# Three edits to the order of copies, turns and output matmuls around windowed attention in an eight-core transformer block

## The chip, the cores and the metric

The kernel runs on the 8 cores of one Trainium2 chip. Every core runs the same program on its own inputs: batch 0 or 1, and one quarter of the 1024 tokens as its share of the output. The metric is the device time of the slowest core in microseconds (us). A core has five engines: PE (TensorE, matmuls), DVE (VectorE), ACT (ScalarE), POOL (GpSimd) and SP (SyncE, which here only issues transfers). They meet through semaphores alone.

## What is computed

The reference runs four residual layers over x of 2 x 1024 x 128: windowed attention with a relative term, a gated feed-forward, a linear attention, and the feed-forward again. The change lies in the first:

```python
q = (x @ W_q).reshape(b, t, H, D)          # H = 16 heads, D = 64
k = (x @ W_k).reshape(b, t, H, D)
v = (x @ W_v).reshape(b, t, H, D)
content_logits = jnp.einsum('bthd,bThd->bhtT', q + content_bias, k)
rel_keys = enc[idx] @ W_rel + b_rel
relative_logits = jnp.einsum('bthd,Ttd->bhtT', q + relative_bias, rel_keys)
attn = (content_logits + relative_logits) * (1.0 / jnp.sqrt(jnp.float32(HID)))
band = (jnp.abs(i[:, None] - i[None, :]) <= WINDOW // 2)      # 16 tokens each way
p = jax.nn.softmax(attn + -INF * (1.0 - band), axis=-1)
out = jnp.einsum('bhtT,bThd->bthd', p, v).reshape(b, t, HID)
return out @ W_o + b_o
```

Behind it the feed-forward computes `r * (relu(xk @ W_k.T) ** 2 @ W_v.T)` with `r = sigmoid(xr @ W_r.T)`.

## The kernel before

The program is written engine by engine, one block of instructions for each, and every engine runs its block strictly in the order of the source. There is no scheduler: what a `for` loop or an `if` puts first, runs first.

The 1024 tokens are taken in two chunks (c = 0 and 1) of 512 (CH), each of 4 blocks of 128. The 16 heads are taken in 8 pairs (p). In the text n = 8 c + p numbers the pairs through both chunks. For one pair the work passes through the engines like this:

- PE `proj` (L654, L658): queries into PSUM bank 0, keys into banks 1 and 2. ACT `evac_proj` (L1052, L1056) copies them out. PE does this 5 pairs ahead in chunk 0 and 2 pairs ahead in chunk 1.
- PE `scores` (L675) into bank 5 or 6. DVE adds the relative term (L1339) and takes the maximum (L1343), POOL subtracts it (L452, `sub_max`), ACT exponentiates (L1063, `exp_s`), DVE sums (L1348) and inverts (L1351), POOL multiplies (L457, `norm`).
- PE `turn_probs` (L689) transposes the pair's probabilities, four matmuls, into a PSUM bank, as a rule bank 7. ACT `evac_probs` (L1067) copies them to `pt`. PE turns pair p - 3 after the scores of pair p.

W_v and W_o are folded into one matrix per head, `wvo`. PE computes it in two halves (`value_weights`, L698) behind the scores of pairs 4 and 6 of chunk 0, into banks 3 and 4; ACT copies each half in two instructions (`evac_value_weights`, L1072). `relative` (L623) computes relative terms for the later blocks, and DVE takes them out (L1288); relative(5) waits for the last wvo copies, relative(7) for DVE's second evacuation.

When a chunk's pairs are done, `weigh_values(c, v)` (L711) multiplies the inputs of a window by the probabilities, in 8 steps v: steps 0 to 3 are the four blocks with the first 8 heads, steps 4 to 7 the same blocks with the other 8. ACT and DVE copy the even and odd heads of each step (L1077, L1356; the semaphores `ze_ev` and `zo_ev` count them). Then `values_out(c, k)` (L721) sums 16 matmuls, one for each head, with `wvo` into the output of block k, in the bank that Y_BANKS names (bank 7 for blocks 0 and 1 of chunk 1). In chunk 1 the last three pairs are turned between the first steps, and `turn_mid(0)` (L770), `project(0)` (L780) and `turn_keys(0)` (L788) of the following layers stand between the outputs.

A PSUM bank that one engine has filled is free again when its copy is done. `pt_ev` counts the copies to `pt`, `q_ev` and `k_ev` those of the queries and keys, `norm_done` the normalised pairs, `s_added` the additions on DVE. A turn waits for its pair's `norm_done` and for its bank: `pt_ev >= n` when bank 7 was used by the pair before, `pt_ev >= n - 1` behind a pair that went to another bank, and `k_ev` of all pairs for a turn into bank 2.

A matmul of 32-bit numbers is two records in the trace, so a head of `values_out` is two records and 16 heads are 32; the scores of one pair are 32 records.

Of the kernel before, what the change touches and what calls it, by code (L numbers as in the profile page):

```python
# [21 lines left out]
H, D = 16, 64  # L22
NP_ = H // 2
CH = 512
CB = CH // P
NC = NT // CH
# [27 lines left out]
FOLD_AT = (4, 6)  # L54
STEP_BANKS = ((5, 0), (0, 5))
Y_BANKS = (4, 7, 7, 4)
TURN_BANKS = {NP_ - 3: 2, NC * NP_ - 2: 2}
WARM_START = (9, 7)
WARM_TAIL = (6, 2, 12, 4, 3)
WARM_DEN = (3, 3)  # L60
# [90 lines left out]
def need(eng, semaphore, n):  # L151

    if n > 0:
        eng.wait_ge(semaphore, n)


def program(nc, ins, out_dram, xn_dram, rel_dram, rotated_dram):
    ctx = ExitStack()
    with ctx:
# [172 lines left out]
        NS = len(STEPS)  # L332
# [253 lines left out]
        def _(pe):  # L586
            t = nc.tensor
# [91 lines left out]
            def turn_probs(c, p):  # L679
                n = c * NP_ + p  # L680
                t.wait_ge(norm_done, n + 1)
                if n - 1 in TURN_BANKS:
                    t.wait_ge(pt_ev, n - 1)
                elif n in TURN_BANKS:
                    t.wait_ge(k_ev, (c + 1) * NP_)
                else:
                    need(t, pt_ev, n)
                for k in range(CB):
                    mm = t.transpose(ps[:, TURN_BANKS.get(n, 7), k * P:(k + 1) * P], pr_bufs[n % 3][:, k].rearrange("p h w -> p (h w)"), ident[:])  # L689
                mm.then_inc(pt_ps, 1)  # L690
# [23 lines left out]
                mm.then_inc(pv_ps, 1)  # L714

            def values_out(c, k, heads=range(H)):
                n = c * NS + CB + k + 1
                t.wait_ge(ze_ev, n)
                t.wait_ge(zo_ev, n)
                for h in heads:  # L720
                    mm = t.matmul(ps[:, Y_BANKS[c * 2 + k // 2], (k % 2) * P:(k % 2 + 1) * P], zh[:, h, k * P:(k + 1) * P], wvo[:, h, :],  # L721
                                  start=(h == 0), stop=(h == H - 1))
                if k % 2 and heads[-1] == H - 1:
                    mm.then_inc(y_ps, 1)
# [82 lines left out]
            for c in range(NC):  # L807
# [53 lines left out]
                    turn_probs(c, NP_ - 2)  # L861
                weigh_values(c, 3)
                if c == 1:
                    turn_probs(c, NP_ - 1)
                t.wait_ge(pt_ev, (c + 1) * NP_)
                weigh_values(c, 4)
                weigh_values(c, 5)
                if c == 1:
                    turn_mid(0)
                values_out(c, 0)  # L870
                if c == 1:
                    project(0)
                weigh_values(c, 6)
# [139 lines left out]
        def _(act):  # L1013
# [51 lines left out]
            def evac_probs(c, p):  # L1065
                a.wait_ge(pt_ps, c * NP_ + p + 1)
                a.copy(pt[:, p, :], ps[:, TURN_BANKS.get(c * NP_ + p, 7), :]).then_inc(pt_ev, 1)  # L1067

            def evac_value_weights(k):
                a.wait_ge(wvo_ps, k + 1)  # L1070
                for par in range(2):
                    a.copy(wvo[:, HH * k + par:HH * (k + 1):2, :], ps[:, 3 + par, :].rearrange("p (h e) -> p h e", e=E)).then_inc(wvo_ev, 1)  # L1072
# [62 lines left out]
            for c in range(NC):  # L1135
                if c == 1:
                    rstd_of(0, f_mv, f_ln, f_rstd)
                for p in range(NP_ + 1):
                    if (c, p) == (1, NP_):
                        evac_even(c, 1)  # L1140
                    if p >= 1:
                        exp_s(c, p - 1)
                    if c == 0 and p in FOLD_AT:
                        evac_value_weights(FOLD_AT.index(p))
                    if (c, p) == (1, 4):
                        sigmoid(0)
                    if p + AHEAD[c] < NP_:
                        evac_proj(c, p + AHEAD[c])
                    if p >= 3:
                        evac_probs(c, p - 3)  # L1150
                    if (c, p) == (1, NP_ - 1):
                        evac_even(c, 0)
                    if c == 1:
                        if p == 1:
                            turned(0)
                        if p == 2:
                            softplus(0)
                            relu_square(0)
                        if p == 6:
                            rstd_of(0, b_mv, b_ln, b_rstd)  # L1160
                if c == 0:
                    evac_probs(c, NP_ - 2)
                    evac_proj(1, 0)
                    evac_probs(c, NP_ - 1)
                    evac_proj(1, 1)
                    for v in range(NS):
                        evac_even(c, v)
                else:
                    evac_probs(c, NP_ - 2)
                    evac_even(c, 2)  # L1170
                    evac_even(c, 3)
                    evac_probs(c, NP_ - 1)
                    evac_even(c, 4)
                    turned_mid(0)
                    evac_even(c, 5)
                    exp_neg(0)
                    evac_even(c, 6)
                    keep_keys(0)
                    rstd_of(1, f_mv, f_ln, f_rstd)
                    evac_even(c, NS - 1)  # L1180
                    turned(1)
                    softplus(1)
                    relu_square(1)
# [425 lines left out]
```

## Time and profile before

| | |
|---|---|
| median of 3 runs | 230.34 us (229.94 to 258.28) |
| the profiled execution | 232.59 us |
| span of its slowest core (core 1) | 230.8 us |
| spans of the eight cores | 227.3 to 230.8 us |
| PE busy on core 1 | 216.9 us (94%), 2020 matmul records |
| PE weight loads | 146.5 us (63%) |
| DVE busy | 156.0 us (68%) |
| ACT busy | 134.7 us (58%) |
| POOL busy | 102.1 us (44%) |
| data queue | 12672 packets, 15.46 MB |
| instruction queue of 16 packets | 0.26 MB |

The profile is one execution, shown for one core: busy time for each engine, and rows for groups of instructions. PE is busy in 94% of the span, but its records overlap, since matmuls are pipelined; where it waits, a row says for how long and for whom. "issue" as a releaser means that the engine waited for nothing that the profile shows. The records' ends are modelled on PE, so the distance from one start to the next is the better measure of what a group of matmuls costs. Pairs 0 to 7 are worked on from 27 to 59 us, the outputs of the first chunk until 83 us, pairs 8 to 15 until 116 us, and the outputs of the second chunk with the feed-forward until 141 us; the linear attention takes most of the rest.

### The profile page before, as it was taken

How to read it: one execution, taken by the hardware profiler on the slowest of the kernel's cores; microseconds unless marked ns; L12 is line 12 of the kernel's file. 1: busy time of each engine (PE TensorE's matmuls, PEld its weight loads, DVE VectorE, ACT ScalarE, POOL GpSimd, SP SyncE). 2: the span in 40 equal slices, each digit the busy share in tenths (PEclk: the TensorE clock that was granted, in tenths of full speed). 3: DMA queues.
4: the chain of work that ended last, by engine and by line, in shares of the span. 5: the costliest groups of instructions: out<-in, count | busy, mean ns of one | idle time of the engine just before them, and what ended most of it. 6: DMA issues, size and time to landing. Idle time of an engine off the chain costs nothing.

```text
span 230.8 us, 5043 instructions; the slowest of 8 cores (227.3 to 230.8 us)
## 1 busy us (share of the span) xinstructions
PE 216.9 (94%) x2020; PEld 146.5 (63%) x2020; DVE 156.0 (68%) x270; ACT 134.7 (58%) x228; POOL 102.1 (44%) x130
## 2 busy tenths in 40 slices
PE   7979999699999999999989997988999999999993
PEld 3565567477799976676889995753444444444752
DVE  5672679766341158889853636969999898998433
ACT  2415577636731129998752242428999798898212
POOL 4102149948539305464700820084999996020000
PEclk9999999889999999999999999999999999999998
DMA  6959599915599100000000000000050000000000
GB/s 121 265 180 235 123 275 319 183 27 186 110 221 196 31 0 3 0 3 0 4 0 3 0 3 0 1 0 3 23 161 25 0 4 0 3 0 0 3 0 23
DMA packets 12694, 15.77 MB, mean 68 GB/s; under 512 B 864, under 2 KB 9600, under 8 KB 12288
## 3 DMA queue, kind: packets, MB, share of 16 engines
q1 hardware_dynamic: 12672, 15.46, 27.5%
q8 instruction: 16, 0.26, 0.5%
q14 instruction: 6, 0.05, 0.1%
HBM read 12.49 MB, written 2.97 MB: 67 GB/s over the span
## 4 chain that ended last, share of the span: by engine, by line
PE 64%; ACT 16%; DVE 8%; POOL 3%; DMA 3%; issue 3%; SPq 1%; DVEq 0%; ACTq 0%
PE ps L721 13%; PE ps L711 7%; PE ps L960 6%; ACT arena L1207 6%; PE ps L658 6%; ACT arena L1212 6%; PE ps L654 6%; PE ps L921 5%; PE ps L675 5%; DMA x_tok<-in_x 3%; PE ps L623 3%; PE ps L689 3%; PE ps L592 2%; PE ps L967 2%; ACT kt L1056 1%
## 5 line engine op out<-in xcount | busy, mean ns | idle before, releaser
L1557 DVE RECIPROCAL arena<-ps 128x257 f32<-128x257 f32 x32 | 54.5, 1753 | 4.0 <-PE ps L921 4.0
L960 PE MATMUL ps<-arena,pt 128*64 128x257 f32 x256 | 34.6, 392 | 0.0
L452 POOL TENSOR_TENSOR sm<-sm,mx 128x512 f32<-128x512 f32 x16 | 16.7, 1044 | 32.3 <-DVE mx L1343 32.2
L721 PE MATMUL ps<-wvo,arena 128*128 128x128 f32 x256 | 30.6, 277 | 0.0
L721 PEld LDWEIGHTS ps<-wvo,arena 128*128 128x128 f32 x256 | 29.4, 192 | 0.7
L1207 ACT ACTIVATE arena<-ps 128x771 f32<-128x771 f32 x32 | 26.0, 813 | 5.3 <-PE ps L921 5.3
L1212 ACT ACTIVATE arena<-arena 128x771 f32<-128x771 f32 x32 | 27.1, 846 | 0.8
L960 PEld LDWEIGHTS ps<-arena,pt 128*64 128x64 f32 x256 | 15.6, 136 | 15.0 <-issue 9.7
L921 PE MATMUL ps<-xw,kbuf 32*128 32x257 f32 x256 | 22.9, 427 | 1.5 <-ACT arena L1207 1.4
L447 POOL TENSOR_TENSOR rm<-rm,mask 128x512 f32<-128x512 f32 x12 | 13.5, 1148 | 22.2 <-DMA rm<-relative 22.2
L1356 DVE COPY arena<-ps 128x512 f32<-128x512 f32 x16 | 10.9, 686 | 18.0 <-PE ps L711 18.0
L921 PEld LDWEIGHTS ps<-xw,kbuf 32*128 32x128 f32 x256 | 10.0, 183 | 14.0 <-ACT arena L1207 10.7
L711 PE MATMUL ps<-pt,xw 64*128 64x128 f32 x256 | 17.7, 282 | 1.0 <-ACT pt L1067 0.7
L658 PEld LDWEIGHTS ps<-xT,band 128*128 128x128 f32 x64 | 11.7, 190 | 10.6 <-issue 4.5
L654 PE MATMUL ps<-xT,band 128*128 128x512 f32 x32 | 17.5, 628 | 0.8 <-ACT xT L1038 0.8
L481 POOL TENSOR_TENSOR pt<-late 128x512 f32<-128x512 f32 (+2 forms) x24 | 17.8, 772 | 0.5 <-POOL late L474 0.2
L658 PE MATMUL ps<-xT,band 128*128 128x272 f32 x64 | 17.7, 399 | 0.1
L711 PEld LDWEIGHTS ps<-pt,xw 64*128 64x128 f32 x256 | 15.4, 187 | 3.3 <-issue 1.7
L1077 ACT COPY arena<-ps 128x512 f32<-128x512 f32 x16 | 9.4, 586 | 12.5 <-PE ps L711 12.5
L468 POOL TENSOR_TENSOR late<-kbuf,rest_in 128x256 f32<-128x256 f32 (+1 forms) x3 | 2.7, 907 | 27.7 <-DVE kbuf L1463 27.7
L1339 DVE TENSOR_TENSOR sm<-ps,rm 128x512 f32<-128x512 f32 x16 | 10.8, 678 | 6.1 <-PE ps L675 6.1
L1056 ACT COPY kt<-ps 64x544 f32<-64x544 f32 x22 | 13.3, 606 | 2.4 <-PE ps L658 2.1
(192 smaller groups left out, 362.2 us busy)
## 6 DMA issues: line engine op xcount, KB each, us to landing
rm<-relative SPq DMA_DIRECT2D x12, 256.0 KB, 7.0
xw<-normalised SPq DMA_DIRECT2D x4, 512.0 KB, 10.6
relative<-fbuf SPq DMA_DIRECT2D x6, 264.0 KB, 2.6
rest_in<-in_rest SPq DMA_DIRECT2D x1, 1543.5 KB, 15.0
band<-in_band SPq DMA_DIRECT2D x1, 1028.0 KB, 9.7
xw<-rotated SPq DMA_DIRECT2D x8, 128.5 KB, 2.6
rm<-relative SPq DMA_DIRECT2D x8, 128.0 KB, 3.6
arena<-in_value SPq DMA_DIRECT2D x1, 1024.0 KB, 11.0
```

The source lines that it names most:

```text
L452: g.tensor_tensor(sm[:, n % 2], sm[:, n % 2], over_window, ALU.subtract).then_inc(sub_done, 1)
L481: ins_ = g.tensor_tensor(wf[:, quad % 2, r, first:first + n], rk[:, first:first + n, at].unsqueeze(3).broadcast_to([P, n, DB, DB]), v_tok[ ...
L654: t.matmul(ps[:, 0, :], wq[:, p * P:(p + 1) * P], xT[:, HALO + c * CH:HALO + (c + 1) * CH], start=True, stop=True).then_inc(q_ps, 1)
L658: mm = t.matmul(ps[:, 1 + k, 0:KH], wk[:, p * P:(p + 1) * P], xT[:, c * CH + k * KH:c * CH + (k + 1) * KH], start=True, stop=True)
L711: mm = t.matmul(ps[:, STEP_BANKS[c][v % 2] + par, w * P:(w + 1) * P].rearrange("p (g t) -> p g t", t=SUB), xwin[rows, c, win, :], pt[rows, ...
L721: mm = t.matmul(ps[:, Y_BANKS[c * 2 + k // 2], (k % 2) * P:(k % 2 + 1) * P], zh[:, h, k * P:(k + 1) * P], wvo[:, h, :], start=(h == 0), st ...
L921: mm = t.matmul(ps[:, bank, 0:NQ], kT[rows, jb * P:(jb + 1) * P], mq[rows, quad, :], start=True, stop=True)
L960: mm = t.matmul(ps[h * D:(h + 1) * D, Z_BANKS[pair], 0:NQ], wf[:, quad % 2, r, jb].rearrange("p a d -> p (a d)"), r_buf[:, jb, r, :], star ...
L1056: ins_ = a.copy(kt_bufs[buf][rows, par, :].rearrange("p (a t) -> p a t", a=2), ps[rows, 1:3, 0:KH])
L1207: a.activation(r_buf[:, jb, 0:ACT_ROWS, :], ps[:, ACT_BANK:ACT_BANK + ACT_ROWS, 0:NQ], ACT.Ln).then_inc(ln_done, 1)
L1212: a.activation(v, v, ACT.Exp, scale=-1.0).then_inc(r_act, 1)
L1557: d.reciprocal(r_buf[:, s % BLK, ACT_ROWS, :], ps[:, DVE_BANKS[s % 2], 0:NQ]).then_inc(r_dve, 1)
```

## The change

Three edits.

1. ACT, chunk 0: at p = 4 and p = 6 `evac_value_weights` is moved behind `evac_proj` and `evac_probs`.
2. TURN_BANKS gets two more entries. n = 11 (pair 3 of chunk 1) is turned into bank 0 in place of 7 and waits for `q_ev` of all 16 pairs. n = 15 (the last) is turned into bank 2 in place of 7, as n = 14 is already, and so waits for the copy of n = 14. n = 12 now waits for the copy of n = 10 only.
3. PE, chunk 1: `values_out(1, 0)`, 16 heads at once before, is split. Heads 0 and 1 stand before the turn of n = 15, heads 2 to 7 after it and before the wait for the last copy to `pt`, heads 8 to 15 where all 16 stood. A part of `values_out` that holds heads of the first half only waits for the step of that half alone. Before heads 0 and 1 PE waits for the copy of n = 13, which leaves bank 7.

```diff
-TURN_BANKS = {NP_ - 3: 2, NC * NP_ - 2: 2}
+TURN_BANKS = {NP_ - 3: 2, NC * NP_ - 5: 0, NC * NP_ - 2: 2, NC * NP_ - 1: 2}
@@ turn_probs
                 t.wait_ge(norm_done, n + 1)
-                if n - 1 in TURN_BANKS:
+                if n in TURN_BANKS and TURN_BANKS.get(n - 1) != TURN_BANKS[n]:
+                    t.wait_ge(k_ev if TURN_BANKS[n] else q_ev, (c + 1) * NP_)
+                elif n not in TURN_BANKS and n - 1 in TURN_BANKS:
                     t.wait_ge(pt_ev, n - 1)
-                elif n in TURN_BANKS:
-                    t.wait_ge(k_ev, (c + 1) * NP_)
                 else:
                     need(t, pt_ev, n)
@@ values_out
-                n = c * NS + CB + k + 1
+                n = c * NS + CB * (heads[-1] >= NP_) + k + 1
@@ PE, behind the pairs
                 weigh_values(c, 3)
                 if c == 1:
+                    t.wait_ge(pt_ev, NC * NP_ - 2)
+                    values_out(c, 0, range(2))
                     turn_probs(c, NP_ - 1)
+                    values_out(c, 0, range(2, NP_))
                 t.wait_ge(pt_ev, (c + 1) * NP_)
                 weigh_values(c, 4)
                 weigh_values(c, 5)
                 if c == 1:
                     turn_mid(0)
-                values_out(c, 0)
+                values_out(c, 0, range(NP_ if c else 0, H))
@@ ACT, in the loop over the pairs
                     if p >= 1:
                         exp_s(c, p - 1)
-                    if c == 0 and p in FOLD_AT:
-                        evac_value_weights(FOLD_AT.index(p))
                     if (c, p) == (1, 4):
                         sigmoid(0)
                     if p + AHEAD[c] < NP_:
                         evac_proj(c, p + AHEAD[c])
                     if p >= 3:
                         evac_probs(c, p - 3)
+                    if c == 0 and p in FOLD_AT:
+                        evac_value_weights(FOLD_AT.index(p))
```

On ACT, at pairs 4 to 6 of chunk 0, the order before is this. A row is an instruction or a run of equal ones (output <- input, shape, count); `pr` and `x` hold exponentials, `pt` turned pairs, `wvo` the folded weights. The kernel's line numbers grow by 3 with the change.

```order
L1063 ACTIVATE pr<-sm 128x512
L1072 COPY wvo<-ps 128x4x128 x2
L1067 COPY pt<-ps 128x512
L1063 ACTIVATE pr<-sm 128x512
L1067 COPY pt<-ps 128x512
L1063 ACTIVATE x<-sm 128x512
L1072 COPY wvo<-ps 128x4x128 x2
L1067 COPY pt<-ps 128x512
```

And with the change, on the same stretch of ACT:

```order
L1066 ACTIVATE pr<-sm 128x512
L1070 COPY pt<-ps 128x512
L1075 COPY wvo<-ps 128x4x128 x2
L1066 ACTIVATE pr<-sm 128x512
L1070 COPY pt<-ps 128x512
L1066 ACTIVATE x<-sm 128x512
L1070 COPY pt<-ps 128x512
L1075 COPY wvo<-ps 128x4x128 x2
```

Both times the two copies to `wvo` have moved behind one copy to `pt`; the exponentials keep their places.

On PE, at the end of chunk 1's pairs, the difference is this, from the turn of n = 14 (L689, with `x`) on. L711 is `weigh_values`, L721 `values_out`, L770 `turn_mid`, L780 `project`.

```order
 L689 MATMUL ps<-ident,x 128x128 x4
 L711 MATMUL ps<-pt,xw 128x128 x8
-L689 MATMUL ps<-ident,pr 128x128 x4
+L721 MATMUL ps<-wvo,arena 128x128 x2
+L689 MATMUL ps<-ident,pr 128x128 x4
+L721 MATMUL ps<-wvo,arena 128x128 x6
 L711 MATMUL ps<-pt,xw 128x128 x16
 L770 MATMUL ps<-ident,fbuf 128x128 x4
-L721 MATMUL ps<-wvo,arena 128x128 x16
+L721 MATMUL ps<-wvo,arena 128x128 x8
 L780 MATMUL ps<-rest_in,x 128x128 x8
```

Two heads have moved before the last turn and six behind it, ahead of steps 4 and 5; eight are left in the old place. The turn of n = 11 keeps its place; only its bank and its wait differ.

## Rows read from the trace of the kernel before

**Rows 1.** Cores: us from first to last instruction, mean granted TensorE clock.
```profile
core 0: 227.7 us, clock 0.999
core 1: 230.8 us, clock 0.989
...
core 4: 228.9 us, clock 1.000
```

**Rows 2.** All engines in order of time, core 0: start us, us, instructions [idle before].
```profile
40.33 1.04 POOL L457 TENSOR_TENSOR x<-x,rtot 128x512 f32<-128x512 f32 x1
...
42.69 0.63 PE L689 MATMUL ps<-ident,x 128*128 128x128 f32 x4 [1.60 <-ACT pt L1067]
43.24 1.08 PE L675 MATMUL ps<-kt,qt 128*32 128x128 f32 x32
...
44.26 1.16 PE L698 MATMUL ps<-arena 64*128 64x128 f32 x16
...
44.50 0.69 ACT L1063 ACTIVATE x<-sm 128x512 f32<-128x512 f32 x1 [0.56 <-POOL sm L452]
...
46.94 2.05 PE L623 MATMUL ps<-kbuf,xT 128*128 128x264 f32 x8
...
47.08 0.69 DVE L1339 TENSOR_TENSOR sm<-ps,rm 128x512 f32<-128x512 f32 x1 [0.45 <-PE ps L675]
...
49.24 1.27 DVE L1288 TENSOR_TENSOR fbuf<-ps,kbuf 128x528 f32<-128x528 f32 x2
```

**Rows 3.** All engines in order of time, core 1, end of chunk 1's pairs.
```profile
107.66 0.63 PE L689 MATMUL ps<-ident,x 128*128 128x128 f32 x4 [0.57 <-ACT pt L1067]
...
111.86 1.25 DVE L1356 COPY arena<-ps 128x512 f32<-128x512 f32 x2
...
112.65 1.16 PE L711 MATMUL ps<-pt,xw 64*128 64x128 f32 x16
...
114.33 1.04 POOL L457 TENSOR_TENSOR pr<-pr,rtot 128x512 f32<-128x512 f32 x1 [1.10 <-DVE rtot L1351]
...
115.43 0.66 PE L689 MATMUL ps<-ident,pr 128*128 128x128 f32 x4
...
116.76 2.06 PE L711 MATMUL ps<-pt,xw 64*128 64x128 f32 x32 [0.67 <-ACT pt L1067]
```

**Rows 4.** The chain that ended last, core 0: start us, us, what.
```profile
41.00 1.05 ACT wvo L1072 x2
42.05 0.50 ACT pt L1067
```

**Rows 5.** PE in order of time, core 4.
```profile
42.47 0.63 PE L689 MATMUL ps<-ident,x 128*128 128x128 f32 x4 [0.97 <-ACT pt L1067]
43.02 0.41 PE L675 MATMUL ps<-kt,qt 128*32 128x128 f32 x5
43.93 1.06 PE L675 MATMUL ps<-kt,qt 128*32 128x128 f32 x27 [0.49 <-issue]
44.92 1.16 PE L698 MATMUL ps<-arena 64*128 64x128 f32 x16
```

**Rows 6.** PE in order of time, core 1.
```profile
44.83 1.92 PE L675 MATMUL ps<-kt,qt 128*32 128x128 f32 x27 [0.29 <-issue]
46.67 1.85 PE L698 MATMUL ps<-arena 64*128 64x128 f32 x16
```

**Rows 7.** DMA queues, core 4, 40 to 44 us: packets, MB, share of 16 engines.
```profile
q8 instruction: 1, 0.02, 1.5%
```

**Rows 8.** DMA queues, core 0, 40 to 44 us, its only queue.
```profile
q1 hardware_dynamic: 1295, 0.65, 100.6%
```

**Rows 9.** The chain that ended last, core 1: start us, us, what.
```profile
116.13 0.58 ACT pt L1067
...
125.85 3.77 PE ps L721 x32
```

**Rows 10.** Stretch 44.6 to 48.4 us, core 1: us, PE busy, PEclk, DMA share, GB/s.
```profile
44.60:48.40 3.80, 3.57 (x43) 0.55 0.59 112
```

## Prediction

> **What bounds the kernel now.** I read the spans of the cores first. The slowest, core 1, takes 230.8 us and has a mean clock of 0.989; core 0 takes 227.7 us and core 4 takes 228.9 us, at full clock [rows 1]. The profiled execution took 232.59 us, so 1.8 us lie around the slowest span. The median of the runs shown, 230.34 us, then stands for a slowest span of about 228.5 us: no core of such a run can have lost what core 1 lost. The sum is made on the trace's spans and taken off the median.
>
> Next I read PE's list in order of time. PE is busy in 94% of the span, and between 43 us and 140 us it hardly ever stands, so only a hole in PE is worth anything there. The change touches three: 1.60 us before the turn of pair 2 in the first chunk [rows 2], 0.57 us before the turn of pair 3 in the second chunk, n = 11, and 0.67 us after the last pair's turn [rows 3]. Together 2.84 us is all that could be won.
>
> **First edit: folded weights copied after the turned pair.** At p = 4 ACT runs the exponential of pair 3, two copies to wvo (1.05 us), then the copy of pair 1 to pt (42.05 to 42.55) [rows 4]; PE's turn of pair 2, into the same bank 7, starts 0.14 us after that, at 42.69 [rows 2]. With the two groups swapped the pt copy ends at 41.50 and the turn can start at 41.64, 1.05 us earlier. The other thing it waits for, the normalising of pair 2 on POOL, starts at 40.33 and takes 1.04, so it is there at 41.37 [rows 2]. Nothing behind the wvo copies gets later: the exponential of pair 4 follows the same three copies in either order. At p = 6 the swap puts the other two wvo copies behind a pt copy. The exponential of pair 5 starts at 44.50, held by POOL [rows 2]; with it, a pt copy and two wvo copies behind each other (0.6, 0.5 and 1.05 us) they end near 46.65, and relative(5) on PE waits for them. Eight records of relative(4) and (5) start at 46.94 and take 2 us [rows 2]; moved up by 1.05, relative(4) runs from 45.9 to 46.9, so relative(5) finds the copies done with 0.25 us to spare. On DVE the addition for pair 7 idles 0.45 us for PE, and behind it stand the two evacuations at 49.24, the second of which relative(7) needs [rows 2]; that chain can move up by what it idled there and before, about 0.8 us, and ends as PE comes to it. So on a core like core 0 about 1.0 to 1.05 us go through to the end of the chunk.
>
> Cores 1 and 4 show a second limit. Inside the scores that follow this turn PE stops after five records, and what the trace names is "issue", which is no semaphore. On core 4 the scores take from 43.02 to 44.92, 1.90 us, where core 0 needs 43.24 to 44.26, 1.02 us: 0.88 us lost [rows 2, 5]. On core 1 the stop stands before the same 27 records [rows 6]. A stop at a fixed record, on some cores only, looks like instructions that come late. In the stretch 40 to 44 us a packet of the instruction queue lies on core 4 [rows 7] and none on core 0, where the data packets take 100.6% of the 16 engines [rows 8], so that its packet came before. This edit moves neither the data traffic nor what PE does ahead of its hole, so nothing asks for that packet earlier. On a core whose instructions come late the turn moves up by 1.05 us, and the scores wait 1.05 us longer after their fifth record: nothing is won. Such a core is also the slowest, core 4 against core 0, and the time is that of the slowest core.
>
> The Trainium skill says on this (Runtime: NRT & Kernel Launch, section "Instruction fetch mechanics") that an engine's next block of instructions is fetched by its own DMA while the current one runs, and that crossing a block is mostly hidden. By that rule the sum would have the whole 1.05 us; the rows of cores 1 and 4 speak against it where the queues are full.
>
> So the edit is worth between 0 (a late core is the slowest) and 1.05 us (none is late). The median's span of 228.5 us lies 0.8 above core 0 and 0.4 below core 4, so nearer to a late core. I take 0.2 us.
>
> **Second edit: pair n = 11 turned into bank 0.** The turn no longer waits for the pt copy of n = 10, which opened its hole of 0.57 us, but for the last query copy, which stands two instructions ahead of that on ACT. So it can start at 107.1 in place of 107.66 [rows 3], and the scores behind it end 0.57 us earlier. But weigh_values(2), at 112.65, waits for the first of DVE's two copies at 111.86, over near 112.5, and DVE has no idle row between 104 and that one [rows 3]. DVE's chain doesn't begin earlier, so PE gets its hole back before 112.6. The value lies between 0 and 0.57 us; by DVE's row it is nearest to 0.05. The added wait has behind it only scores that need that query copy too, and costs nothing.
>
> **Third edit: eight heads of block 0 around the last turn, last turn into bank 2.** The last turn runs from 115.43 to 116.09; then PE stands until ACT, which copies step 3 first, has copied it to pt (116.13 to 116.71), and goes on at 116.76 [rows 3, 9]: 0.67 us idle. Sixteen heads cost 3.77 us where nothing disturbs them [rows 9], so one is 0.236, two 0.47, six 1.41 and eight 1.89. In the new order, counted from 115.5: two heads to 116.0, turn to 116.6, six heads to 118.0. ACT copies the last pair by 117.3, well ahead of PE. weigh_values(4) starts at 118.0, 1.23 us later than now, and 1.89 us of heads are gone from behind: 0.66 us won. The new waits hold nothing up: the pt copy of n = 13 and the first step's halves are done before 114 us, and all that is queued behind them on PE is the last turn. That turn now waits for the copy of n = 14, which ACT begins a microsecond before, and still for POOL, whose last normalising ends at 115.37 [rows 3]. The other eight heads need step 4's halves, and weigh_values(5), 1.0 us, and the turn of xh lie between. Bounds: 0.3 us (changing banks and operands costs half the hole) and 0.67. I take 0.65. From there to 140 us PE is busy again.
>
> **Sum:** 0.2 + 0.05 + 0.65 = 0.9 us; 230.34 - 0.9 = 229.4 us.
>
> **The rivals.**
> A. *All of it arrives.* No core's instructions are late enough; the slowest core wins 1.05 + 0.05 + 0.65. For it: core 0 shows no stop in those scores. Against: the two slowest cores do. 230.34 - 1.75 = 228.6 us. That is also what the rule above gives.
> B. *More.* The second edit's 0.57 us pass as well, 228.0 us. DVE's row speaks against it.
> C. *Nothing arrives.* The first edit is swallowed by late instructions, the third by a wait of the remaining heads for step 4's copies: 230.2 to 230.5 us. Against: over 1.0 us of other work on PE lies over those copies.
> D. *Slower: PE's clock falls on the slowest core.* On core 1 the hole of 1.60 us and the stop behind it were followed by 3.8 us with a granted clock of 0.55, so mostly 1.2 GHz in place of 2.4 [rows 10]: 27 records took 1.84 us (44.83 to 46.67) where 27/32 of 1.02 is 0.86, the next sixteen 1.85 where core 0 has 1.16 [rows 2, 6]; together 1.67 us. On core 4 the hole was 0.97 and the clock held. The change leaves a late core as much idle time, in another split. It decides as soon as the median run has one such fall on its slowest core, since 1.67 is more than all that the sum wins: 230.34 - 0.7 + 1.67 = 231.3 us. The Trainium skill (TensorE: Matmul & The Clock Gate, Part 1) says that the array's clock is halved unless activity releases it; core 1's row agrees.
>
> **How the numbers follow.** Forecast 0.48, A 0.22, B 0.05, C 0.15, D 0.10. The range takes in A, the forecast and C, with some tenths for the executions (229.94 and 230.34 are both of this kernel): 228.2 to 230.5 us; outside lie B, D and some tails. A measurement of this kernel can tell about 2%, 4.6 us, from no change. No case reaches that: 0.03 faster, 0.94 the same, 0.03 slower, for what I have not seen.
>
> **What would show it.** First edit: the turn of pair 2 starts right behind a pt copy that stands ahead of the wvo copies, its hole is near 0.55 us, and late cores show a longer "issue" stop in the scores behind it. Second: no hole at the turn of n = 11, but one of about 0.5 us in all before weigh_values(0) to (2). Third: two and six heads around the last turn, no hole before weigh_values(4), and project(0) 0.6 us earlier measured from weigh_values(3). The prediction is wrong if the slowest core's span falls by 1.7 us too, or if the clock column shows a new low stretch.

## The result and the profile after

| | before | after |
|---|---|---|
| median, 20 runs each | 230.92 us | 229.45 us |
| ratio | | 0.993, 95% interval 0.9907 to 0.9953 |
| gain by the ratio | | 1.6 us (1.1 to 2.1) |
| the profiled execution | 232.59 us | 231.33 us |

Ratios, their intervals and the mean spans further down are of the fast executions alone: neither die over 1% longer at a lower clock, and the time within 1.5% of the fastest.

The forecast was 229.4 us, and 229.45 us was measured, but this agreement is luck in part, since two errors cancelled: beside it the kernel before took 230.92 us and not the 230.34 that the sum started from, and the change brought 1.6 us where the sum had 0.9. That 0.9 lies just outside the interval. The gain is below the 2% at which a change of this kernel counts, so the verdict is "the same", though the interval leaves out 1.

The cores of the profiled execution, the rows that answer to [rows 1]:

```profile
core 0: 226.3 us, clock 1.000
core 1: 227.2 us, clock 1.000
core 2: 228.4 us, clock 0.998
core 3: 228.0 us, clock 1.000
core 4: 229.5 us, clock 0.991
```

To compare the cores of two kernels piece by piece I cut PE's list into three stretches, each from the start of one group to the start of another. The first goes from the scores of pair 5 to weigh_values(0) of the first chunk (it holds the first edit), the second from there to the first scores of the second chunk (no edit), the third from there to project(0) (the second and third edits).

| stretch | before, undisturbed | after, undisturbed | difference |
|---|---|---|---|
| first | 16.37 us | 15.46 us | -0.91 |
| second | 23.70 us | 23.70 us | 0 |
| third | 39.64 us | 38.95 us | -0.69 |

An undisturbed core gains 1.6 us. The third stretch is the same to 0.03 us on all eight cores. In the first and second some cores take longer, and on all of these PE stops at one of two records; on two of them (core 1 before, 18.58 us, and core 4 after, 18.60 us) the clock falls behind the stop as well. Core 2 before reads 16.04 us in the first, because it starts late, at 40.50 us, and so waits less at the hole. More of this below.

First edit, all engines in order of time, core 0 of the kernel after (answers to [rows 2] and [rows 4]; lines stand three higher):

```profile
40.55 1.04 POOL L457 TENSOR_TENSOR x<-x,rtot 128x512 f32<-128x512 f32 x1
...
40.62 0.70 ACT L1066 ACTIVATE pr<-sm 128x512 f32<-128x512 f32 x1 [2.07 <-POOL sm L452]
41.23 0.57 ACT L1070 COPY pt<-ps 128x512 f32<-128x512 f32 x1
...
41.70 1.08 ACT L1075 COPY wvo<-ps 128x512 f32<-128x512 f32 x2
...
41.94 0.63 PE L689 MATMUL ps<-ident,x 128*128 128x128 f32 x4 [0.63 <-ACT pt L1070]
```

ACT now copies to pt at 41.23, right behind the exponential, and the two wvo copies follow at 41.70. PE's turn of pair 2 starts behind the pt copy. Its hole is 0.63 us and was 1.60 us.

Second and third edits, PE in order of time, core 1 of the kernel after (answers to [rows 3]):

```profile
104.13 0.66 PE L689 MATMUL ps<-ident,x 128*128 128x128 f32 x4
...
109.77 1.16 PE L711 MATMUL ps<-pt,xw 64*128 64x128 f32 x16 [0.46 <-DVE arena L1359]
...
112.54 0.71 PE L721 MATMUL ps<-wvo,arena 128*128 128x128 f32 x4
113.08 0.60 PE L689 MATMUL ps<-ident,pr 128*128 128x128 f32 x4
113.52 1.50 PE L721 MATMUL ps<-wvo,arena 128*128 128x128 f32 x12
114.95 2.06 PE L711 MATMUL ps<-pt,xw 64*128 64x128 f32 x32
```

The hole of 0.57 us ahead of the turn of n = 11 is gone (104.13 starts without one), but 0.46 us have come back at 109.77, where weigh_values(2) waits for DVE. Behind it two heads (4 records), the last turn, six heads (12 records) and weigh_values(4) follow each other without a hole; there were 0.67 us before.

### The profile page after: what moved, and what is told of

Its sections match the earlier page's. It is cut to its first block, busy times and chain, and to the rows that moved or that the text cites. A ratio compares the mean times of both kernels' runs of the same rounds, so it can differ in the third digit from the quotient of the medians.

```text
span 229.5 us, 5042 instructions; the slowest of 8 cores (226.3 to 229.5 us)
## 1 busy us (share of the span) xinstructions
PE 216.3 (94%) x2017; PEld 146.7 (64%) x2020; DVE 156.0 (68%) x270; ACT 134.1 (58%) x228; POOL 102.1 (44%) x130
## 3 DMA queue, kind: packets, MB, share of 16 engines
q1 hardware_dynamic: 12672, 15.46, 27.4%
## 4 chain that ended last, share of the span: by engine, by line
PE 65%; ACT 15%; DVE 11%; issue 4%; POOL 4%; DVEq 0%; ACTq 0%
PE ps L721 13%; PE ps L963 6%; PE ps L711 6%; ACT arena L1210 6%; ACT arena L1215 6%; PE ps L924 5%; PE ps L658 5%; PE ps L654 5%; PE ps L592 4%; PE ps L675 4%; PE ps L623 3%; PE ps L689 2%; PE ps L970 2%; DVE sm L1342 1%; POOL sm L452 1%
## 5 line engine op out<-in xcount | busy, mean ns | idle before, releaser
L721 PE MATMUL ps<-wvo,arena 128*128 128x128 f32 x256 | 31.0, 277 | 0.0
L721 PEld LDWEIGHTS ps<-wvo,arena 128*128 128x128 f32 x256 | 29.5, 192 | 0.8
L711 PE MATMUL ps<-pt,xw 64*128 64x128 f32 x256 | 17.8, 282 | 0.8 <-DVE arena L1359 0.5
L711 PEld LDWEIGHTS ps<-pt,xw 64*128 64x128 f32 x256 | 15.4, 187 | 3.1 <-issue 1.4
L675 PE MATMUL ps<-kt,qt 128*32 128x128 f32 x384 | 14.1, 285 | 1.2 <-issue 1.2
```

The lines of the kernel that those rows point to most:

```text
L675: mm = t.matmul(ps[j * SUB:(j + 1) * SUB, 5 + p % 2, k * P:(k + 1) * P].rearrange("p (w h) -> p h w", h=2), qt_bufs[buf][:, q0:q0 + SUB], ...
L711: mm = t.matmul(ps[:, STEP_BANKS[c][v % 2] + par, w * P:(w + 1) * P].rearrange("p (g t) -> p g t", t=SUB), xwin[rows, c, win, :], pt[rows, ...
```

## The slow cores of the kernel after

Core 4, the slowest, PE in order of time (answers to [rows 5] and [rows 6]):

```profile
42.04 0.63 PE L689 MATMUL ps<-ident,x 128*128 128x128 f32 x4 [0.65 <-ACT pt L1070]
42.60 0.41 PE L675 MATMUL ps<-kt,qt 128*32 128x128 f32 x5
44.20 1.83 PE L675 MATMUL ps<-kt,qt 128*32 128x128 f32 x27 [1.20 <-issue]
45.96 2.00 PE L698 MATMUL ps<-arena 64*128 64x128 f32 x16
```

Again PE stops after the fifth record of the scores of pair 6, and the releaser is "issue". The stop is longer than any in the profile before, and the clock falls behind it: from 44.20 to 45.96 us is 1.76 us, where the same 27 records behind a stop take 0.99 us at full clock (43.93 to 44.92 us, [rows 5]). Core 3 shows a second place, in the second stretch: the first 16 heads of output are split after 28 records.

```profile
62.33 3.39 PE L721 MATMUL ps<-wvo,arena 128*128 128x128 f32 x28
67.12 0.71 PE L721 MATMUL ps<-wvo,arena 128*128 128x128 f32 x4 [1.40 <-issue]
```

This second stop adds 0.56 us (cores 1 and 2), 1.11 us (core 5) and 1.66 us (core 3) to the second stretch. I had not looked at it when I predicted, though core 4 of the kernel before lost 0.48 us there.

## The experiments

Theory: the stops are instructions that have not arrived when PE comes to them, because the transfer that brings them stands in queues filled with data. The first edit is then worth 0.9 us on every core whose instructions are there in time, and less where PE now gets to the gap before they do. Rivals: the slowest core is slow for another reason; the stops belong to a moment or a place, not to a count of instructions; they come of the second chunk's token load.

### The kernel before again, and each edit alone

These four ran on one chip beside 35 runs of the kernel before (median 231.19 us).

> The kernel before once more, for the spans of all cores in many executions and for the places at which PE stops. Theory L (instructions of PE that come late, on some cores only): undisturbed cores need 16.37 us from the scores of pair 5 to weigh_values(0), 23.70 from there to the second chunk and 39.64 from there to project(0), as in the first profile; every core that needs more has an 'issue' stop after the fifth record of the scores of pair 6 or after the 28th record of the first output. Rival theory M (cores differ for other reasons): cores differ in other stretches too. Time: 230.9 us, ratio 1.000.

Measured: 231.61 us, ratio 1.0015 (0.9987 to 1.0044). Undisturbed stretches 16.37, 23.70 and 39.64 us. Only core 4 stopped in pair 6 (0.2 us). The three slowest cores, 1, 2 and 3 (228.6 to 229.2 us), read 16.37 or 16.38 us in the first stretch and 24.81, 24.54 and 24.82 us in the second. So the slowest core of the kernel before can be one that has its instructions of pair 6 in time and is late at the second place. Every core that needs longer has a stop at one of the two places, and the third stretch is 39.63 to 39.66 us on all: the rival, that cores differ in other stretches too, falls for these. Ahead of them cores do differ: the scores of pair 5 start between 39.36 and 40.40 us.

The first edit alone:

```diff
                         exp_s(c, p - 1)
-                    if c == 0 and p in FOLD_AT:
-                        evac_value_weights(FOLD_AT.index(p))
                     if (c, p) == (1, 4):
...
                         evac_probs(c, p - 3)
+                    if c == 0 and p in FOLD_AT:
+                        evac_value_weights(FOLD_AT.index(p))
```

> The kernel before with the first edit alone (wvo copies behind the pt copy). Theory S (my sum): undisturbed cores fall from 16.37 to about 15.3 to 15.5 us in the stretch from the scores of pair 5 to weigh_values(0), cores with late instructions fall by nothing, and the time of the slowest core falls by 0.2 us, ratio 0.999. Rival F (the slowest core is mostly an undisturbed one, or late by less than the edit gives): the time falls by the whole 0.9 to 1.0 us, ratio 0.996. Both: an 'issue' stop inside the scores of pair 6 is seen on more cores, or longer, than before.

Measured: 230.75 us, ratio 0.9988 (0.9958 to 1.0017), so 0.3 us less (from 1.0 less to 0.4 more): that holds both the 0.2 us of the sum and the 0.9 us of the rival. The first stretch is 15.45 to 15.47 us on three cores, and 15.62, 15.89, 16.07, 16.16 and 17.32 us on five that stopped in pair 6. Core 5 stopped longest:

```profile
42.52 0.41 PE L675 MATMUL ps<-kt,qt 128*32 128x128 f32 x5
44.46 1.06 PE L675 MATMUL ps<-kt,qt 128*32 128x128 f32 x27 [1.53 <-issue]
```

The second edit alone:

```diff
-TURN_BANKS = {NP_ - 3: 2, NC * NP_ - 2: 2}
+TURN_BANKS = {NP_ - 3: 2, NC * NP_ - 5: 0, NC * NP_ - 2: 2}
...
-                if n - 1 in TURN_BANKS:
+                if n in TURN_BANKS and TURN_BANKS.get(n - 1) != TURN_BANKS[n]:
+                    t.wait_ge(k_ev if TURN_BANKS[n] else q_ev, (c + 1) * NP_)
+                elif n not in TURN_BANKS and n - 1 in TURN_BANKS:
                     t.wait_ge(pt_ev, n - 1)
-                elif n in TURN_BANKS:
-                    t.wait_ge(k_ev, (c + 1) * NP_)
```

> The kernel before with the second edit alone (n = 11 turned into bank 0). Theory S: the hole of 0.57 us at that turn closes and comes back before weigh_values(2), which DVE's copy at a fixed time holds; the stretch from the second chunk's start to project(0) falls from 39.64 by 0.05, time 0.0 to 0.1 us less, ratio 1.000. Rival P (PE keeps it): the stretch falls by 0.5, ratio 0.998.

Measured: 230.80 us, ratio 0.999 (0.996 to 1.0019). The third stretch is 39.63 to 39.65 us on all cores, as before. PE on core 0:

```profile
103.90 0.66 PE L689 MATMUL ps<-ident,x 128*128 128x128 f32 x4
...
109.53 1.16 PE L711 MATMUL ps<-pt,xw 64*128 64x128 f32 x16 [0.46 <-DVE arena L1356]
...
113.64 2.06 PE L711 MATMUL ps<-pt,xw 64*128 64x128 f32 x32 [0.68 <-ACT pt L1067]
```

The hole moved from the turn at 103.90 to 109.53, and the edit is worth nothing by itself.

The third edit alone, with the waits in turn_probs and values_out as in the change:

```diff
-TURN_BANKS = {NP_ - 3: 2, NC * NP_ - 2: 2}
+TURN_BANKS = {NP_ - 3: 2, NC * NP_ - 2: 2, NC * NP_ - 1: 2}
...
                 if c == 1:
+                    t.wait_ge(pt_ev, NC * NP_ - 2)
+                    values_out(c, 0, range(2))
                     turn_probs(c, NP_ - 1)
+                    values_out(c, 0, range(2, NP_))
...
-                values_out(c, 0)
+                values_out(c, 0, range(NP_ if c else 0, H))
```

> The kernel before with the third edit alone (heads of block 0 around the last turn, last turn into bank 2). Theory S: the stretch from the second chunk's start to project(0) falls from 39.64 to about 39.0, the hole of 0.67 us before weigh_values(4) is gone; this part lies behind all late instructions, so the slowest core keeps it: 0.65 us less, ratio 0.997. Rival C (given back at the remaining heads or later): stretch 39.6, ratio 1.000.

Measured: 231.18 us, ratio 1.0007 (0.9977 to 1.0038). The third stretch is 38.93 to 38.96 us on all eight cores, 0.70 us less than before.

The profiles put the gains where the table above has them. The times of the single edits don't show them: the three ratios multiply to 0.9985, all edits together gave 0.993, and each alone is known to about 0.3%. The spans of the cores in all these executions tell more (mean and standard error of the mean, us). The span of an execution's median core scatters far less than that of its slowest.

| | executions | median core | slowest core |
|---|---|---|---|
| kernel before | 35 | 228.16 ± 0.04 | 229.39 ± 0.10 |
| first edit alone | 10 | 227.48 ± 0.09 | 228.99 ± 0.26 |
| second edit alone | 10 | 228.07 ± 0.04 | 229.15 ± 0.27 |
| third edit alone | 11 | 227.58 ± 0.07 | 229.42 ± 0.28 |
| another chip: kernel before | 17 | 228.20 ± 0.07 | 229.44 ± 0.14 |
| the same chip: kernel after | 5 | 226.69 ± 0.14 | 227.56 ± 0.29 |

The median core gains 0.7, 0.1 and 0.6 us by the single edits, 1.3 us in all, and 1.5 us by all three together. On the slowest core the single edits give 0.4, 0.2 and 0.0 us, each to about 0.3, and all three 1.9 us. Why the slowest core gains more by all three than by the sum of the single ones, or whether that is scatter, was not settled.

### Where PE stops: 13 more matmuls ahead

```diff
+            for _ in range(SHIFT):
+                t.matmul(ps[:, 7, 0:32], idle_early[:, 0:P], idle_early[:, 0:32], start=True, stop=True)
```

SHIFT is 13. This and the next three were first run on a chip whose cores 0 to 3 had a mean granted clock of 0.95 to 0.99 in nearly every execution, so of those runs I read cores 4 to 7 alone; there the kernel before has a median span of 227.9 us. The kernel after was not run on that chip.

> The kernel after, with 13 more matmuls of 32 columns (26 TensorE instructions) ahead of everything, in a stretch where TensorE only warms up. Nothing that is waited for changes. Theory 1 (the stop marked 'issue' falls where TensorE comes to instructions that have not arrived yet, at a fixed count of instructions): the stop after the fifth record of the scores of pair 6 moves 13 records ahead, to a 28|4 split of the scores of pair 5, in front of the hole of 0.6 us before the last turn, which takes it in; scores of pair 5 to weigh_values(0) is 15.46 us on every core whose stop is below 0.6 us, and no core shows a 5|27 split in pair 6. The second stop moves from 28|4 to 15|17 in the first 32-record group of output rows of the first chunk and stays as frequent (first values to second chunk 23.7 us, 24.3 to 25.4 where it strikes). Time against the kernel after about 0.3 us lower. Rival (the stop belongs to the place or to the moment, at about 43 us, and not to a count): 5|27 stays, two to three cores of eight at 15.9 or more.

Measured: the profiled execution and the one behind it took 520 us, more than twice the usual, for a reason that is not known, and can't be compared. The other four executions gave cores 4 to 7 a median of 227.3 us, against 226.3 us for the kernels below. So I repeated it on another chip, beside 18 runs of the kernel before (231.19 us):

> 13 more small matmuls ahead of everything. If the stop is tied to a count of TensorE's instructions: it stands in the scores of pair 5 (28 records and 4 in place of 32), none in pair 6 after five records, and the hole before the last turn takes it in up to 0.6 us; the second stands 13 records earlier in the first output rows. Median up to 0.3 us below the kernel after's. If it is tied to the place or the moment: as in the kernel after.

Measured: 231.89 us, ratio 1.0011 (0.9978 to 1.0044), against 229.67 us, ratio 0.9919 (0.9887 to 0.9952), for the kernel after on the same chip: 2.2 us more, with intervals that don't overlap. PE on core 5:

```profile
40.51 1.07 PE L678 MATMUL ps<-kt,qt 128*32 128x128 f32 x29
43.28 0.41 PE L678 MATMUL ps<-kt,qt 128*32 128x128 f32 x3 [1.70 <-issue]
43.62 0.66 PE L692 MATMUL ps<-ident,x 128*128 128x128 f32 x4
...
63.96 1.94 PE L724 MATMUL ps<-wvo,arena 128*128 128x128 f32 x15
66.19 2.05 PE L724 MATMUL ps<-wvo,arena 128*128 128x128 f32 x16 [0.29 <-issue]
```

The stop in pair 6 is gone, and one stands after the 29th record of pair 5, twelve records earlier counting the turn's four. The second moved from 28 to 15 records, thirteen earlier. Counted from the first matmul of the program, the first stop has 335 matmul records ahead of it in the kernels before and after and 336 with the shift; the second has 582 ahead of it in all three. So both are tied to a count of PE's instructions, which the rival denied. With PE's weight loads counted too, 700 and 1212 instructions lie ahead, 512 apart, and the earlier stop of core 4 of the kernel before, at 36.15 us, has 444 ahead, 256 fewer: the instruction queue's packets of 16 KB fit as blocks of 256 instructions.

But the time became worse, and my expectation of a small gain fell. The instructions came no earlier (the instruction queue's packet landed at 41.79 us, PE went on at 43.28), and PE now reached the gap at about 41.5 us, so it stood longer. The hole ahead of the turn of pair 2 took in its 0.64 us, not the rest: the first stretch is 16.41, 16.41 and 16.81 us on cores 6, 7 and 5, and 18.80 us on core 0, where the clock fell. Seven cores of eight stopped there, three more than in the kernel after on that chip. The clock fell more often too: in 8 of the 12 executions the slowest core has a mean clock of 0.993 or lower, in the kernel after on that chip in 2 of 7. Where the stop was short the hole did take it in, as expected: on core 1 it was 0.32 us, the turn behind it starts without a hole, and the first stretch is 15.45 us.

```profile
41.34 0.41 PE L678 MATMUL ps<-kt,qt 128*32 128x128 f32 x3 [0.32 <-issue]
41.68 0.66 PE L692 MATMUL ps<-ident,x 128*128 128x128 f32 x4
```

### The load that stands in front: the rest of the inputs held back

```diff
-            sp.dma_start(rest_in[:], ins["rest"]).then_inc(rest_loaded, 16)
...
             load_tokens(0)
+            sp.wait_ge(s_ps, 7)
+            sp.dma_start(rest_in[:], ins["rest"]).then_inc(rest_loaded, 16)
```

This transfer of 1.54 MB is issued ahead of the first chunk's tokens and holds what only later layers use.

> The kernel after, with the load of the rest of the inputs held until the scores of the seventh pair are out, so that less is moved between 38 and 44 us. Theory 1 (the stop in the scores of pair 6 comes because the transfer that brings the instructions waits behind the data of that stretch): no 5|27 split in pair 6 on nearly all cores, scores of pair 5 to weigh_values(0) 15.46 us on them, no clock fall there; median about 0.5 us below that of the kernel after. Theory 2 (instructions are late whatever the traffic): the stop stays on two to three cores of eight and the time is that of the kernel after. Rival: the load held back collides with the transfers at 58 to 66 us, and the second stop in the first output rows grows.

Measured on the first chip: cores 4 to 7 at a median of 226.3 us, ratio not given because of the lower clock on the others. The profiled execution shows no stop in pair 6 on any of eight cores, and none at the second place on cores 4 to 7, which read 15.45 to 15.47 us and 23.70 us.

The second chunk's tokens held instead:

```diff
+            sp.wait_ge(s_ps, NP_ + 1)
             load_tokens(1)
```

> The kernel after, with the second chunk's token windows loaded only when the second chunk's first scores are out, instead of at about 64 us. Theory 1: the stop after the 28th record of the first output rows (first values to second chunk 24.3 to 25.4 us on half of the cores) comes from this load; it goes, and the stretch is 23.7 us on every core; the stop in pair 6 stays; median about 0.5 us below that of the kernel after. Rival: that stop comes from the late window loads at 58 to 64 us, which are untouched, and stays as it is: same time as the kernel after. If the tokens then come too late for the second chunk's values (wanted at about 103 us, loaded in some 10 us from 82), the second stretch of 38.95 us would grow.

Measured: cores 4 to 7 at 226.35 us. Two of these four cores still stopped at the second place, as core 6 shows, and the third stretch stayed at 38.93 to 38.96 us on them, so the tokens came in time:

```profile
62.07 3.39 PE L722 MATMUL ps<-wvo,arena 128*128 128x128 f32 x28
65.76 0.71 PE L722 MATMUL ps<-wvo,arena 128*128 128x128 f32 x4 [0.30 <-issue]
```

So the second stop does not come from this load alone.

> The kernel after with both loads held (the rest of the inputs until the seventh pair's scores, the second chunk's tokens until the second chunk). If both stops come from data in front of instructions, every core shows 15.46 and 23.70 us, the slowest core stands only as far above the median core as their starts differ (about 0.5 us), and the median is about 1 us below that of the kernel after, ratio to the kernel before about 0.989. If neither does, it is the kernel after's time, ratio 0.993.

Measured: cores 4 to 7 at 226.3 us; one of them stopped at the second place (24.55 us), none in pair 6. The medians of these three versions are the same to 0.05 us: the median core of them shows nothing of what a hold is worth.

On another chip, all cores at full clock, the kernel after, the first load held and both held ran beside each other (kernel before: 231.19 us, 18 runs):

> The kernel after, unchanged, as the row beside which the next three are read: 0.993 of the kernel before, scores of pair 5 to weigh_values(0) 15.46 us and first values to second chunk 23.7 us on undisturbed cores, 0.4 to 3 us more on two or three cores of eight in each of the two stretches.

Measured: 229.67 us, ratio 0.9919 (0.9887 to 0.9952), a gain of 1.9 us (1.1 to 2.6); the 0.9 us of the sum lies outside this interval too. Stops in pair 6 on cores 0, 5, 6 and 7, at the second place on cores 1, 2 and 3; every core has one or the other but core 4.

> The kernel after with the load of the rest of the inputs held until the seventh pair's scores. In the run on a chip whose first die ran at a lower clock, no core of eight had a stop in the scores of pair 6. If data traffic ahead of the instructions makes that stop: none again, 15.46 us on all eight cores, the second stretch as in the kernel after, median 0.3 to 0.6 us below the kernel after's. If that was the other chip: two to three cores of eight with a stop, as in the kernel after, and the same median.

Measured: 228.98 us, ratio 0.9911 (0.988 to 0.9942). No stop on any core at either place: the first stretch is 15.45 to 15.47 us on seven cores and 14.83 us on core 0, which starts late, at 41.64 us, and the second is 23.70 us on all eight. The spans of the profiled execution are 225.6 to 227.1 us.

> Both loads held. If both stops come of data in front of instructions: 15.46 and 23.7 us on nearly all cores, the slowest core within 0.6 us of the median core (1.1 us apart in the kernel after), ratio to the kernel before about 0.989. If the second stop comes of the late window loads: as with the first load held alone.

Measured: 228.84 us (228.21 to 229.13), ratio 0.9894 (0.9864 to 0.9924). One core of eight stopped, at the second place (24.27 us).

The queues show what the hold did. Kernel after, core 5, DMA queues (packets, MB, share of 16 engines) from 36 to 38 us, where PE's instructions have not come:

```profile
q1 hardware_dynamic: 335, 0.60, 124.7%
q14 instruction: 1, 0.01, 1.8%
```

and from 40 to 42.5 us, where they come:

```profile
q1 hardware_dynamic: 181, 0.63, 85.1%
q8 instruction: 1, 0.02, 2.3%
```

With the first load held, the same core from 36 to 38 us:

```profile
q1 hardware_dynamic: 95, 0.05, 8.2%
q8 instruction: 1, 0.02, 2.9%
```

and from 40 to 42.5 us:

```profile
q1 hardware_dynamic: 921, 0.46, 118.5%
```

The packet landed at 37.30 us in place of 42.07, almost five microseconds earlier. From 40 to 42.5 us the queue is full here too, now with the first chunk's tokens, which are issued at 36.32 us in place of 39.38; but by then the packet is through. The same goes for the second place: the packet that belongs to it starts at 62.5 to 63.6 us on all eight cores of the kernel after, and with the first load held at 54.7 to 56.6 us on six of them and at 61.3 and 62.1 us on the other two. On PE of that core, kernel after and then with the load held:

```profile
42.67 0.41 PE L675 MATMUL ps<-kt,qt 128*32 128x128 f32 x5
43.52 1.06 PE L675 MATMUL ps<-kt,qt 128*32 128x128 f32 x27 [0.43 <-issue]
```

```profile
41.85 0.63 PE L690 MATMUL ps<-ident,x 128*128 128x128 f32 x4 [0.64 <-ACT pt L1071]
42.41 1.08 PE L676 MATMUL ps<-kt,qt 128*32 128x128 f32 x32
```

So the traces show that the hold takes the stops away. What that is worth in time is not shown: by the ratios the first hold gains 0.2 us on the kernel after and both 0.6 us, and the intervals overlap. The version with both held has the lowest ratio here, 0.8 to 1.4% below the kernel before. In none of the 12 executions with a load held on that chip has a core a mean clock of 0.993 or lower. The kernel before with the same loads held was not tried, nor was each edit with them held.

## Why the prediction was right and where it missed

**First edit, undisturbed core: right, a little less.** 1.0 to 1.05 us were forecast, 0.91 came. The term was the chain's 1.05 us for the two wvo copies [rows 4]. But the records of ACT overlap, and in order of time on core 0 of the kernel before it reads:

```profile
41.00 1.05 ACT L1072 COPY wvo<-ps 128x512 f32<-128x512 f32 x2
41.95 0.59 ACT L1067 COPY pt<-ps 128x512 f32<-128x512 f32 x1
```

From start to start the two copies hold the third up by 0.95 us, and by about that the hole shrank, from 1.60 to 0.63 us. Another 0.06 us was lost behind: the second group of `relative` takes 1.92 us to the next turn in place of 1.86. Measured from the scores of pair 5, PE comes to it 0.97 us earlier, and DVE's first evacuation starts only 0.91 us earlier (at 48.56 us with these scores at 40.23, before at 49.24 with 40.00). That this evacuation is what holds PE there fits, but no row names it.

**First edit, late core: the mechanism was right, its price was not.** The prediction said that such a core's instructions don't come earlier, and that the scores wait longer after their fifth record. The four profiles whose ACT order is the old one (the kernel before twice, the second and the third edit alone) show a stop in pair 6 on 4 cores of 32. The three with the new order (the kernel after twice, the first edit alone) show one on 12 of 24. In the two profiles of the kernel after, the instruction queue's packet landed at 41.5 to 42.7 us on the cores that stopped, and at 39.7 to 41.4 us on the others; with the old order PE comes to that record 0.9 us later. "Nothing is won" holds for a core that would have stopped in either order. The Trainium skill (Runtime: NRT & Kernel Launch, section "Instruction fetch mechanics") says that crossing into the next block is mostly hidden. The traces agree for undisturbed cores; with a full queue PE idles 0.2 to 2.2 us there.

**First edit, its worth for the time: the step that failed.** It was "Such a core is also the slowest, core 4 against core 0, and the time is that of the slowest core", and with it the choice of 0.2 us between 0 and 1.05. I took two cores of one profile for all runs, and read even these too simply. Core 4's span is 1.2 us above core 0's. Of this only 0.26 us lies in the first stretch (16.62 against 16.36 us): the 0.88 us lost in the scores had a hole ahead of them that was 0.63 us shorter (0.97 against 1.60 us), which I did not set against it. Another 0.48 us lies in the second stretch, and 0.41 us ahead of both, where core 4 has a stop of 0.26 us at 36.15 us.

In the four profiles with the old order the slowest core is late in pair 6 in two (the first profile and the second edit alone, both with a fall of the clock) and at the second place in the other two (the repeat and the third edit alone). To a core of the latter kind the first edit gives all of its 0.9 us. And a core that was not late before, but is now, loses only what its instructions lack. Averaged over the cores of the profiles above, the first stretch went from 16.52 to 15.89 us, 0.6 us less, and the median core of the edit alone gained 0.7 us. For the time, the term is worth 0.9 us by subtraction (1.6 less 0.7, 0.4 to 1.4 us by the interval), and the run of the edit alone has 0.3 us (from 1.0 less to 0.4 more). So 0.2 us was too little for the sum of the three, but the size of this one term in the time stays open.

**Second edit: right.** 0.05 us forecast, 0.00 measured, with the hole back at DVE's copy: 0.46 us, where "about 0.5" was said.

**Third edit: right.** 0.65 us forecast, 0.69 to 0.70 us measured in the third stretch of both kernels that have it; no hole is left where 0.67 us stood, and switching banks and operands cost nothing. The time of the edit alone, ratio 1.0007, does not show it; the median core's span, 0.6 us less, does.

**The rivals.** A, that all of it arrives, is what the times say: 1.75 was its gain, and 1.5 (medians) to 1.6 (ratio) came. Its mechanism, that no core's instructions are late enough, is not what the profiles show: half of the cores with the new order stop in pair 6. It was given less chance than the forecast for the reason that failed. B fell, since the second edit's 0.57 us came back as 0.46 us ahead of weigh_values(2). C fell with the ratio. D, a fall of the clock, does occur in the kernel after (core 4), as in the kernel before (core 1), but it did not decide the median. Its price of 1.67 us was some 0.1 us too high, since 27 records behind a stop take 0.99 us at full clock [rows 5] and not 0.86.

**The two signs of being wrong.** One was a fall of the slowest core's span by 1.7 us too. In the profiled executions it fell by 1.3 us (230.8 to 229.5), but in the repeats on one chip by 1.9 us, to about 0.3 (229.44 to 227.56): so this sign came, and it is the failed step once more. The other was a new low stretch in the clock column, and core 4 of the kernel after has one. Over all executions the slowest core has a mean clock of 0.993 or lower in 5 of 27 of the kernel after and in 7 of 65 of the kernel before, too few in either to reach the median.

## What to carry to other kernels

A stop named "issue" at a fixed record, on some cores only, is worth following in the DMA queues. Removing a wait ahead of it can turn part of the gain into a longer stop, and a large load that nobody needs yet should not stand in the queue while the next instructions are due. The slowest core of one profile need not be slow for the reason that makes it so in the next: before discounting a gain for it, list all the places where cores differ.

## What the runs showed of the hardware

The stops lie at fixed counts of PE's instructions: 444, 700 and 1212 lie ahead of the three places, and 13 small matmuls ahead moved two of them by twelve and thirteen records. Of the stops in pair 6 and their like with the shift, each ended 1.1 to 1.8 us after the instruction queue's packet of 16 KB had landed (42.07 to 43.52 us in the kernel after, 40.20 to 41.34 and 41.79 to 43.28 us with the shift, 42.49 to 44.27 us with the second edit alone).

The granted clock did not follow the idle time. In the kernel after, core 4 idled 0.65 and then 1.20 us, and the stretch behind it was granted half speed (us of the stretch; busy us and instructions of PE, its weight loads, DVE, ACT and POOL; granted clock, DMA share, GB/s):

```profile
44.30:47.75 3.45, 3.45 (x43) 3.02 (x43) 1.84 (x4) 0.68 (x1) 1.68 (x3) 0.51 0.69 129
```

With the first edit alone, core 5 idled 0.64 and then 1.53 us, and the same 27 records took 1.06 us, at full clock. What made the difference was not found.
